# One bank of y sums kept open across the turn from the forward to the reversed pass

## The chip, the core and the metric

The kernel runs on one core of a Trainium2 chip. The metric is the device time of one launch in microseconds. Five engines share the work: TensorE (PE, matmuls into PSUM), VectorE (DVE), ScalarE (ACT), GpSimd (POOL) and SyncE (SP), which here only issues DMAs. Each runs its own instruction stream in order, and they wait for each other by semaphores.

## The reference, cut to what matters

Input x has the shape (4, 96, 48, 48). Layer 0 (a window attention with eight best keys and a small feed-forward part) is not touched. Layer 1 is a selective scan in four directions over the 2304 pixels, for 192 channels and 16 states:

```python
xs  = jnp.stack([xf, xf[..., ::-1], xt, xt[..., ::-1]], axis=1)   # rows, rows reversed, columns, columns reversed
...
phi = jnp.exp(-jnp.cumsum(dA, axis=3))
h   = phi * jnp.cumsum(dbx / (phi + 1e-12), axis=3)
y   = jnp.einsum('bkdln,bknl->bkdl', h, c) + Ds[None, :, :, None]
y1 = y[:, 0]
y2 = y[:, 1, :, ::-1]
...
ys = (y1 + y2 + y3 + y4).reshape(Bs, E, Hs, Ws)
```

So y at a pixel is a sum over 16 states and four directions. A layer norm, a gate and three convolutions follow.

## The kernel before, in words

A loop of four turns (the batches) holds everything. In each turn come layer 0, then layer 1's preparation, then the scan stage, then norm, gate and convolutions.

The scan stage. The 192 channels in two layouts (rows and columns of the image) make three groups g of 128 partitions: g = 0 is channels 0 to 127 by rows, g = 1 the same by columns, g = 2 the last 64 channels by rows in the lower partitions and by columns in the upper. Each group has a forward and a reversed pass, six passes q in all. A pass has three pieces of 768 columns, so there are 18 runs r = 3q + i, and a run has 16 states n. `piece_at(r)` gives the columns: a forward pass goes through 0, 768, 1536, a reversed one through 1536, 768, 0. The last piece of a forward pass (r = 2, 8, 14) and the first of the reversed pass behind it (r = 3, 9, 15) are therefore the same 768 columns.

For each t = 16r + n:
- ACT makes the decay (`decay`, L727, into ring A of 12 buffers) and the guard (`guard`, L741, ring G). A decay waits until the matmul of t - 11 has read its buffer. For runs with a successor ACT also saves the last column (L739).
- POOL multiplies the guard by delta*x (L506) and, three states later, for 10 of 16 states the scan's result by the C row (L521). C rows come to POOL by DMA (SP).
- PE spreads the B row over the partitions (`broadcast`, L1044, into a pair of PSUM banks), the C rows for the other 6 states too, and adds the product of t - 3 to the y sum with an identity matrix (`add_y`, L1071: 2 matmuls of 512 and 256 columns, fp32).
- DVE multiplies with B (`times_b`, L1393), scans (L1407) and, for 6 of 16 states, multiplies with C (L1417).

In between, delta of the next run is made: PE's product, ACT's raw_dt (L657) and softplus pieces, a product of POOL, and DVE's `log1p` (L1328), `dlt` (L1333) and `cumsum` (L1343) at the states 2, 3 and 4. They share the PSUM banks of C with the C rows.

The y sum. Banks 0 and 1 hold the sum over the 16 states of one run. `add_y` opens it with start at n = 0 and closes it with stop at n = 15. `y_run(r - 1)` empties it on DVE at state 3 (Y_AT) of run r, ahead of `dlt`. The first `add_y` of run r comes in PE's order after the broadcast of state 5 and waits for the semaphore y_out. There are 18 emptyings a batch. In a forward pass the sum goes to YS (L1364, a copy), for g = 1 with the earlier result of XS[0] added (L1361, which reads XS[0] with a stride). In the reversed pass YS and the bank go to XS[0] (g = 0, L1368; g = 1, L1371, which writes with a stride) or to RD (g = 2, L1374 for the lower 64 rows, L1377 for the upper with a strided write).

Of the kernel before, what the change touches and what calls it, by code (L numbers as in the profile page):

```python
# [31 lines left out]
NSTATE = 16  # L32
# [15 lines left out]
PC = L // 3  # L48
PC_CUTS = [(0, 512), (512, PC - 512)]
RUNS = 3 * QS  # L50
# [9 lines left out]
LAG, LEAD, Y_AT = 3, 3, 3  # L60
# [60 lines left out]
def build(nc, x, pack, back, xpw, masks, maskq, sels, out):  # L121
    f32, bf16 = mybir.dt.float32, mybir.dt.bfloat16
    ALU, ACT, AX = mybir.AluOpType, mybir.ActivationFunctionType, mybir.AxisListType

    with ExitStack() as ctx:
        def sb(name, shape, dt=f32):
            return ctx.enter_context(nc.sbuf_tensor(name, shape, dt))

        def sig(name, per=1):
            return Signal(ctx, nc, name, per)  # L130
# [8 lines left out]
        XS = [sb(f"scan_input_{g}", [128, L]) for g in range(3)]  # L139
        PBC = sb("b_c_split_rows", [96, 4, L], bf16)  # L140
        RD = sb("dt_and_c_rows", [128, L])
# [15 lines left out]
        def u(at, width=L, rows=128):  # L157
            return U[0:rows, at:at + width]

        def two_banks(bank):  # L160

            return PS[:, bank:bank + 2, :].rearrange("p a n -> p (a n)")[:, 0:PC]
# [13 lines left out]
        def piece_at(r):  # L176

            q, i = divmod(r, 3)
            return (2 - i if q % 2 else i) * PC
# [41 lines left out]
        def small(k, rows=C, n=1):  # L221
            return SM[0:rows, k:k + n]
# [4 lines left out]
        S1, B1C, S2, B2C, DSUM = 84, 87, 90, 93, 96  # L227
# [7 lines left out]
        at = 6 * L  # L235
# [23 lines left out]
        A = [(RING + k) * PC for k in range(RING)]  # L259
# [59 lines left out]
        ch_dve, ch_pool = sig("c_h_vector", RUNS * len(BY_DVE)), sig("c_h_gpsimd", RUNS * len(BY_POOL))  # L319
        c_saved, c_rest_saved = sig("first_c_rows_in_dram", 16), sig("other_c_rows_in_dram", 16)  # L320
        c_ring = [sig(f"c_ring_{k}", 32 * RUNS * len(BY_POOL) // CRING) for k in range(CRING)]
        y_out = sig("y_run_out", RUNS)
        dev_psum, yd_ready, ysq_ready, yvar_psum, yvar_ln, yinv, yunit = (sig(n, p) for n, p in (
            ("y_dev_psum", 4), ("y_dev", 4), ("y_dev2", 4), ("y_var", 2), ("y_var_ln", 2), ("y_inv", 2),
            ("y_unit", 4)))
        y_low = sig("y_run_low_rows", 3)
# [20 lines left out]
        def by_dve(t):  # L347

            r, n = divmod(t, NSTATE)
            return r * len(BY_DVE) + BY_DVE.index(n)  # L350

        def product(b, t):

            if t % NSTATE in BY_POOL:
                return ch_pool.sem, ch_pool.at(b, by_pool(t) + 1)
            return ch_dve.sem, ch_dve.at(b, by_dve(t) + 1)
# [5 lines left out]
        def saved(b, t):  # L362

            q, rest = divmod(t, 3 * NSTATE)
            return carried.sem, carried.at(b, q * 2 * NSTATE + rest + 1)

        def ring(at, t):

            return U[:, at[t % RING]:at[t % RING] + PC]
# [467 lines left out]
        def _(pe):  # L837
# [34 lines left out]
            with pe.Fori(0, BATCH) as b:  # L872
# [188 lines left out]
                def add_y(t):  # L1061

                    r, n = divmod(t, NSTATE)
                    pe.wait_ge(*product(b, t))
                    if t == 0:
                        pe.wait_ge(r1_ready.sem, r1_ready.at(b))
                        pe.wait_ge(c_rows_ready.sem, c_rows_ready.at(b))
                    if n == 0 and r >= 1:
                        pe.wait_ge(y_out.sem, y_out.at(b, r))
                    for c0, cw in PC_CUTS:  # L1070
                        last = mm(PS[:, Y_BANK + c0 // 512, 0:cw], ident,  # L1071
                                  ring(A, t)[:, c0:c0 + cw], start=(n == 0), stop=(n == NSTATE - 1),
                                  skip_group_check=True)
                    last.then_inc(y_added.sem, 1)

                for t in range(PIECES):
                    r, n = divmod(t, NSTATE)
# [11 lines left out]
                    if t >= LAG:  # L1089
                        add_y(t - LAG)  # L1090
# [66 lines left out]
        def _(dve):  # L1157
            v = nc.vector
# [31 lines left out]
            with dve.Fori(0, BATCH) as b:  # L1190
# [38 lines left out]
                for t in range(TILES + 2):  # L1229
                    r = t - 2  # L1230
# [85 lines left out]
                def split_lo(k):  # L1316

                    dve.wait_ge(mid_ready.sem, mid_ready.at(b, k + 1))
                    v.tensor_tensor(LO[:, third(k)], u(R1[k], PC), MID[:, third(k)], ALU.subtract)\
                        .then_inc(lo_ready.sem, 1)  # L1320
# [25 lines left out]
                def turned_piece(ap, at):  # L1346

                    return ap.rearrange("p (h w) -> p w h", w=W)[:, at // H:(at + PC) // H, :]

                def by_column(ap):  # L1350
                    return ap.rearrange("p (w h) -> p w h", h=H)

                def y_run(r):


                    at, g, bank = piece_at(r), r // 6, two_banks(Y_BANK)
                    dve.wait_ge(y_added.sem, y_added.at(b, (r + 1) * NSTATE))
                    if r // 3 % 2 == 0:
                        if g == 1:
                            dve.wait_ge(y_out.sem, y_out.at(b, 6))  # L1360
                            v.tensor_tensor(by_column(u(YS + at, PC)), turned_piece(XS[0], at), by_column(bank),  # L1361
                                            ALU.add).then_inc(y_out.sem, 1)
                        else:
                            v.tensor_copy(u(YS + at, PC), bank).then_inc(y_out.sem, 1)  # L1364
                    else:
                        dve.wait_ge(y_out.sem, y_out.at(b, 3 * (r // 3)))
                        if g == 0:
                            v.scalar_tensor_tensor(out=XS[0][:, at:at + PC], in0=u(YS + at, PC), scalar=small(DSUM, 128),  # L1368
                                                   in1=bank, op0=ALU.add, op1=ALU.add).then_inc(y_out.sem, 1)
                        elif g == 1:  # L1370
                            v.tensor_tensor(turned_piece(XS[0], at), by_column(u(YS + at, PC)), by_column(bank),  # L1371
                                            ALU.add).then_inc(y_out.sem, 1)
                        else:
                            v.scalar_tensor_tensor(out=RD[0:64, at:at + PC], in0=u(YS + at, PC, 64),  # L1374
                                                   scalar=small(DSUM + 1, 64), in1=bank[0:64], op0=ALU.add,
                                                   op1=ALU.add).then_inc(y_low.sem, 1)
                            v.tensor_tensor(turned_piece(RD[64:128, :], at), by_column(U[64:128, YS + at:YS + at + PC]),  # L1377
                                            by_column(bank[64:128]), ALU.add).then_inc(y_out.sem, 1)
# [9 lines left out]
                def times_b(t):  # L1388

                    vk = two_banks(V_BANK[t % 2])  # L1390
                    dve.wait_ge(gu_ready.sem, gu_ready.at(b, t + 1))
                    dve.wait_ge(b_full.sem, b_full.at(b, t + 1))
                    v.tensor_tensor(vk, ring(G, t), vk, ALU.mult).then_inc(v_ready.sem, 1)  # L1393

                times_b(0)
                for r in range(RUNS):
                    q, i = divmod(r, 3)
                    for n in range(NSTATE):
                        t = r * NSTATE + n
                        gk, ak, vk = ring(G, t), ring(A, t), two_banks(V_BANK[t % 2])  # L1400

                        dve.wait_ge(v_ready.sem, v_ready.at(b, t + 1))
                        dve.wait_ge(a_ready.sem, a_ready.at(b, t + 1))
                        if i > 0:
                            dve.wait_ge(*saved(b, t - NSTATE))
                        hk, dk, wk = (gk[:, ::-1], ak[:, ::-1], vk[:, ::-1]) if q % 2 else (gk, ak, vk)
                        v.tensor_tensor_scan(hk, dk, wk, CARRY[:, n:n + 1] if i > 0 else 0.0, ALU.mult, ALU.add)\  # L1407
                            .then_inc(scanned.sem, 1)
                        if t + 1 < PIECES:
                            times_b(t + 1)  # L1410
                        if n == Y_AT and r >= 1:
                            y_run(r - 1)
                        if n in BY_DVE:

                            dve.wait_ge(scanned.sem, scanned.at(b, t + 1))
                            dve.wait_ge(c_full.sem, c_full.at(b, by_dve(t) + 1))
                            v.tensor_tensor(ak, gk, two_banks(C_BANK), ALU.mult).then_inc(ch_dve.sem, 1)  # L1417
                        if t == REST_AT:
                            split_rest(2, XP_BANK[2])
                        if t == REST_LO_AT:  # L1420
                            split_lo(2)
                        if r + 1 < RUNS and n == slot(r, FIRST_LOG1P_AT, LOG1P_AT):
                            log1p(r + 1)
                        if r + 1 < RUNS and n == slot(r, FIRST_DLT_AT, DLT_AT):
                            dlt(r + 1)
                        if r + 1 < RUNS and n == slot(r, FIRST_CUMSUM_AT, CUMSUM_AT):
                            cumsum(r + 1)
# [176 lines left out]
```

## Time and profile before

| | |
|---|---|
| time of three runs, us | 5177.25, 5194.95, 5195.29 (median 5194.95) |
| the profiled execution, us | 5184.79, its span 5182.9, granted TensorE clock 0.939 |
| busy in the span | DVE 85%, POOL 74%, PE 70%, ACT 69%, weight loads 33% |
| DMA | 307.58 MB, mean 59 GB/s |
| the scan stage of batch 0 | about 228 to 1177 us of the span, likewise in the others |

How to read it: the page's busy shares are means over the whole span. The slices in time show four like batches, each with a stretch in which DVE and POOL read 9 tenths (the scan stage) and a shorter one in which they read less. Columns of a timeline row are start, duration, engine, line, operation, output and inputs, and in brackets the idle time of the engine just before it and what ended it. A wait row gives engine, line and what it waited for, then us in total, times and the longest. Windows give the busy us of the engines in a stretch.

### The profile page before, as it was taken

The numbers are of one execution on the slowest core, as the hardware profiler recorded it, in microseconds if no ns is written. First come the engines' busy times: TensorE is split into PE (matmuls) and PEld (weight loads), VectorE is DVE, ScalarE is ACT, GpSimd is POOL, SyncE is SP. The second block draws the span as 40 slices with busy tenths as digits, with TensorE's granted clock in tenths as the row PEclk, the third lists the DMA queues.
The fourth block names the chain that finished last, engine by engine and source line by source line (L and its number), as shares of the span: only waits on it lengthen the run. The fifth ranks groups of instructions, "written<-read, shape, count | busy, mean of one in ns | idle before, by whom it ended". The sixth has DMA issues, their size and how long they took to land.

```text
span 5182.9 us, 52105 instructions
## 1 busy us (share of the span) xinstructions
PE 3605.8 (70%) x12336; PEld 1733.1 (33%) x12336; DVE 4418.9 (85%) x3917; ACT 3586.0 (69%) x4592; POOL 3814.7 (74%) x2252
## 2 busy tenths in 40 slices
PE   7766666668776666666877666666688766666668
PEld 4322222224532222222453222222245322222224
DVE  5599999995559999999555999999955699999995
ACT  4588878872558888886245888888624588888862
POOL 2299999991329999999133999999913399999981
PEclk9899999999889999999988999999998899999999
DMA  0122222220012222222002222222100222222210
GB/s 26 38 85 78 75 77 75 77 68 9 8 42 82 79 74 77 75 77 66 9 8 52 73 83 71 81 72 80 61 14 4 56 72 80 73 80 71 83 58 7
DMA packets 121678, 307.58 MB, mean 59 GB/s; under 512 B 24644, under 2 KB 25412, under 8 KB 120356
## 3 DMA queue, kind: packets, MB, share of 16 engines
q1 hardware_dynamic: 120900, 300.40, 18.8%
q10 hardware_dynamic: 448, 3.54, 0.2%
q8 instruction: 114, 1.87, 0.2%
q14 instruction: 216, 1.77, 0.1%
HBM read 290.87 MB, written 5.90 MB: 57 GB/s over the span
## 4 chain that ended last, share of the span: by engine, by line
issue 31%; DVE 24%; PE 23%; ACT 16%; POOL 5%; DVEq 1%; ACTq 1%; DMA 0%; POOLq 0%; SPq 0%
DVE work L1407 11%; PE psum L854 9%; DVE psum L1393 7%; ACT work L741 5%; ACT work L727 4%; PE psum L1071 3%; POOL work L506 3%; PE psum L1116 2%; POOL work L521 2%; ACT L727 2%; PE psum L917 2%; PE psum L1044 2%; PE psum L901 2%; DVE work L1295 1%; ACT small L739 1%
## 5 line engine op out<-in xcount | busy, mean ns | idle before, releaser
L506 POOL TENSOR_TENSOR work<-work 128x768 f32<-128x768 f32 x1152 | 2076.5, 1819 | 50.2 <-ACT work L741 50.2
L1071 PE MATMUL psum<-work,packed_weights 128*128 128x512 f32 (+1 forms) x4608 | 1793.6, 514 | 152.1 <-DVE work L1364 37.1
L1044 PE MATMUL psum<-b_c_split_rows,state_selectors 96*128 96x512 bf16 x3168 | 808.5, 340 | 1195.7 <-DVE work L1407 1115.8
L521 POOL TENSOR_TENSOR work<-work,c_rows_spread 128x768 f32<-128x768 f32 x720 | 1314.5, 1826 | 184.7 <-DVE work L1407 184.6
L727 ACT ACTIVATE work<-work,neg_a 128x768 f32<-128x768 f32 x1152 | 1010.0, 926 | 618.8 <-PE psum L1071 602.2
L1407 DVE TENSOR_TENSOR_SCAN work<-work,small,psum 128x768 f32<-128x768 f32 x768 | 1388.4, 1808 | 43.9 <-DVE psum L1393 1.9
L741 ACT ACTIVATE work<-work,small,neg_a 128x768 f32<-128x768 f32 x1152 | 1147.9, 1023 | 24.1
L1071 PEld LDWEIGHTS psum<-work,packed_weights 128*128 128x128 f32 x4608 | 828.9, 200 | 919.4 <-issue 763.6
L1393 DVE TENSOR_TENSOR psum<-work,psum 128x768 f32<-128x768 f32 x1152 | 1083.6, 941 | 34.1 <-POOL work L506 26.6
L1044 PEld LDWEIGHTS psum<-b_c_split_rows,state_selectors 96*128 96x128 bf16 x3168 | 201.5, 99 | 1778.0 <-DVE work L1407 1552.0
L1407 DVE TENSOR_TENSOR_SCAN work<-work,psum 128x768 f32<-128x768 f32 x384 | 671.1, 1748 | 14.6 <-ACT work L727 8.9
L1417 DVE TENSOR_TENSOR work<-work,psum 128x768 f32<-128x768 f32 x432 | 407.6, 944 | 15.4 <-PE psum L1044 15.4
L467 POOL COPY work<-work 96x128 f32<-96x128 f32 x72 | 20.6, 286 | 456.1 <-DVE work L1220 456.1
L488 POOL TENSOR_TENSOR work<-work 128x768 f32<-128x768 f32 x72 | 130.1, 1807 | 242.7 <-ACT work L678 242.7
L1295 DVE SCALAR_TENSOR_TENSOR work<-work,packed_weights 128x2304 f32<-128x2304 f32 (+1 forms) x120 | 247.1, 2059 | 4.2
L480 POOL TENSOR_TENSOR work<-work 128x560 f32<-128x560 f32 x72 | 98.4, 1367 | 194.1 <-ACT work L591 193.9
L854 PE MATMUL psum<-work,packed_weights 96*96 96x384 f32 (+1 forms) x432 | 188.7, 606 | 55.0 <-ACT work L568 19.2
L727 ACT ACT_TABLE_LOAD x144 | 184.8, 1283 | 2.6
L741 ACT ACT_TABLE_LOAD x144 | 184.8, 1283 | 2.5
L854 PE MATMUL psum<-work,back_weights 128*128 128x384 f32 (+1 forms) x432 | 151.0, 513 | 20.8 <-DVE work L1455 20.8
L739 ACT ACTIVATE small<-work 128x1 f32<-128x1 f32 x768 | 143.4, 187 | 25.4 <-DVE work L1343 25.4
L497 POOL TENSOR_TENSOR work<-work,scan_input 128x768 f32<-128x768 f32 x72 | 136.9, 1901 | 12.8 <-DVE work L1333 12.8
(170 smaller groups left out, 3659.6 us busy)
## 6 DMA issues: line engine op xcount, KB each, us to landing
c_rows_spread<-c_rows SPq DMA_DIRECT2D x1440, 192.0 KB, 3.3
scan_input<-in_x SPq DMA_DIRECT2D x4, 864.0 KB, 6.6
b_c_split_rows<-work SPq DMA_DIRECT2D x24, 144.0 KB, 2.7
out<-work ACTq DMA_DIRECT2D x4, 864.0 KB, 4.9
b_c_split_rows<-work SPq DMA_DIRECT2D x24, 96.0 KB, 2.2
c_rows<-dt_and_c_rows SPq DMA_DIRECT2D x4, 384.0 KB, 3.8
b_c_split_rows<-work SPq DMA_DIRECT2D x24, 48.0 KB, 1.9
packed_weights<-in_pack SPq DMA_DIRECT2D x1, 1140.0 KB
```

The lines of the kernel that those rows point to most:

```text
L506: nc.gpsimd.tensor_tensor(ring(G, t), ring(G, t), u(UX[r % 2], PC), ALU.mult)\
L521: nc.gpsimd.tensor_tensor(ring(A, t), ring(G, t), CR[:, k * PC:(k + 1) * PC], ALU.mult)\
L727: f(ring(A, t), u(DL[r % 2], PC), ACT.Exp, scale=NA[:, k:k + 1]).then_inc(a_ready.sem, 1)
L739: f(CARRY[:, m:m + 1], U[:, last:last + 1], ACT.Copy).then_inc(carried.sem, 1)
L741: f(ring(G, t), u(CS[r % 2], PC), ACT.Sigmoid, scale=NA[:, k:k + 1], bias=small(LNC, 128))\
L854: last = mm(PS[lo:lo + rows, c, 0:CH], lhs, rhs(c), start=(k == 0), stop=(k == len(lhs_rhs) - 1))
L1044: last = mm(PS[:, bank + c0 // 512, 0:cw], spread, PBC[:, 2 * which + s, at + c0:at + c0 + cw], start=True, stop=True)
L1071: last = mm(PS[:, Y_BANK + c0 // 512, 0:cw], ident, ring(A, t)[:, c0:c0 + cw], start=(n == 0), stop=(n == NSTATE - 1), skip_group_check=True)
L1295: v.scalar_tensor_tensor(out=image(acc), in0=src, scalar=wk, in1=image(acc), op0=ALU.mult, op1=ALU.add)\
L1393: v.tensor_tensor(vk, ring(G, t), vk, ALU.mult).then_inc(v_ready.sem, 1)
L1407: v.tensor_tensor_scan(hk, dk, wk, CARRY[:, n:n + 1] if i > 0 else 0.0, ALU.mult, ALU.add)\
L1417: v.tensor_tensor(ak, gk, two_banks(C_BANK), ALU.mult).then_inc(ch_dve.sem, 1)
```

## The change

In the joined runs (r = 2, 8, 14; `joined(r)` is r % 6 == 2) the bank is not emptied and not restarted: the following run adds its 16 terms to it, and one emptying takes all 32. `emptied(r)` counts the emptyings before run r for the waits on y_out. `y_run(2)`, `y_run(8)` and `y_run(14)` go; `y_run(3)`, `(9)` and `(15)` no longer read YS.

```diff
-        y_out = sig("y_run_out", RUNS)
+        y_out = sig("y_run_out", RUNS - 3)
...
+        def joined(r):
+
+            return r % 6 == 2
+
+        def emptied(r):
+
+            return sum(not joined(k) for k in range(r))
...
-                    if n == 0 and r >= 1:
-                        pe.wait_ge(y_out.sem, y_out.at(b, r))
+                    if n == 0 and r >= 1 and not joined(r - 1):
+                        pe.wait_ge(y_out.sem, y_out.at(b, emptied(r)))
                     for c0, cw in PC_CUTS:
                         last = mm(PS[:, Y_BANK + c0 // 512, 0:cw], ident,
-                                  ring(A, t)[:, c0:c0 + cw], start=(n == 0), stop=(n == NSTATE - 1),
+                                  ring(A, t)[:, c0:c0 + cw], start=(n == 0 and not (r >= 1 and joined(r - 1))),
+                                  stop=(n == NSTATE - 1 and not joined(r)),
                                   skip_group_check=True)
...
                         if g == 1:
-                            dve.wait_ge(y_out.sem, y_out.at(b, 6))
+                            dve.wait_ge(y_out.sem, y_out.at(b, emptied(6)))
...
+                    elif joined(r - 1):
+                        if g == 0:
+                            v.tensor_scalar(XS[0][:, at:at + PC], bank, small(DSUM, 128), None, ALU.add)\
+                                .then_inc(y_out.sem, 1)
+                        elif g == 1:
+                            dve.wait_ge(y_out.sem, y_out.at(b, emptied(6)))
+                            v.tensor_tensor(turned_piece(XS[0], at), turned_piece(XS[0], at), by_column(bank),
+                                            ALU.add).then_inc(y_out.sem, 1)
+                        else:
+                            v.tensor_scalar(RD[0:64, at:at + PC], bank[0:64], small(DSUM + 1, 64), None, ALU.add)\
+                                .then_inc(y_low.sem, 1)
+                            v.tensor_copy(turned_piece(RD[64:128, :], at), by_column(bank[64:128]))\
+                                .then_inc(y_out.sem, 1)
                     else:
-                        dve.wait_ge(y_out.sem, y_out.at(b, 3 * (r // 3)))
+                        dve.wait_ge(y_out.sem, y_out.at(b, emptied(3 * (r // 3))))
...
-                        if n == Y_AT and r >= 1:
+                        if n == Y_AT and r >= 1 and not joined(r - 1):
                             y_run(r - 1)
```

## Rows read from the trace of the kernel before

**Rows 1.** The page, part 1: busy time, share of the span, instructions.
```profile
PE 3605.8 (70%) x12336; PEld 1733.1 (33%) x12336; DVE 4418.9 (85%) x3917; ACT 3586.0 (69%) x4592; POOL 3814.7 (74%) x2252
```

**Rows 2.** Windows: busy us of PE, PEld, DVE, ACT, POOL; PE clock, DMA.
```profile
345.00:1160.00 815.00, 533.65 (x1747) 231.49 (x1746) 801.45 (x657) 658.56 (x833) 777.99 (x439) 0.96 0.24 76
...
397.00:448.30 51.30, 32.89 (x114) 14.31 (x113) 50.44 (x43) 41.91 (x52) 49.65 (x29) 1.00 0.25 76
...
1177.00:1521.00 344.00, 288.22 (x1087) 166.51 (x1086) 179.96 (x220) 142.11 (x192) 65.09 (x64) 0.90 0.06 16
```

**Rows 3.** Waits of DVE, then of POOL, from 345 to 1160 us.
```profile
DVE work L1417 <- PE psum L1044: 2.6, 5, 0.5
DVE work L1407 <- DVE psum L1393: 0.5, 1, 0.5
...
POOL work L521 <- DVE work L1407: 36.7, 33, 1.9
```

**Rows 4.** Timeline of DVE in run 3, state 3.
```profile
407.37 0.94 DVE L1393 TENSOR_TENSOR psum<-work,psum 128x768 f32<-128x768 f32 x1
408.22 0.94 DVE L1364 COPY work<-psum 128x768 f32<-128x768 f32 x1
409.08 0.94 DVE L1333 SCALAR_TENSOR_TENSOR work<-work,psum 128x768 f32<-128x768 f32 x1
```

**Rows 5.** Timeline of DVE in run 9, state 3.
```profile
720.72 1.48 DVE L1361 TENSOR_TENSOR work<-scan_input,psum 128x768 f32<-128x768 f32 x1
722.12 0.94 DVE L1333 SCALAR_TENSOR_TENSOR work<-work,psum 128x768 f32<-128x768 f32 x1
```

**Rows 6.** Groups by line: busy us, mean ns of one, idle before.
```profile
L1393 DVE TENSOR_TENSOR psum<-work,psum 128x768 f32<-128x768 f32 x1152 | 1083.6, 941 | 34.1 <-POOL work L506 26.6 <-PE psum L1044 7.5
...
L1364 DVE COPY work<-psum 128x768 f32<-128x768 f32 x24 | 22.7, 948 | 0.0
...
L1371 DVE TENSOR_TENSOR scan_input<-work,psum 128x768 f32<-128x768 f32 x12 | 17.8, 1482 | 0.0
L1361 DVE TENSOR_TENSOR work<-scan_input,psum 128x768 f32<-128x768 f32 x12 | 17.6, 1470 | 0.0
...
L1368 DVE SCALAR_TENSOR_TENSOR scan_input<-work,small,psum 128x768 f32<-128x768 f32 x12 | 12.0, 1003 | 0.0
```

**Rows 7.** Timeline of DVE in run 16, state 3.
```profile
1085.23 0.99 DVE L1374 SCALAR_TENSOR_TENSOR dt_and_c_rows<-work,small,psum 64x768 f32<-64x768 f32 x1
1086.25 1.49 DVE L1377 TENSOR_TENSOR dt_and_c_rows<-work,psum 64x768 f32<-64x768 f32 x1
1087.78 0.95 DVE L1333 SCALAR_TENSOR_TENSOR work<-work,psum 128x768 f32<-128x768 f32 x1
```

**Rows 8.** Timeline of PE in run 3: the first add_y.
```profile
409.31 1.53 PE L1071 MATMUL psum<-work,packed_weights 128*128 128x512 f32 x4 [1.30 <-DVE work L1364]
```

**Rows 9.** Timeline of DVE: first and last of the five waits, runs 3 and 15.
```profile
438.71 0.95 DVE L1417 TENSOR_TENSOR work<-work,psum 128x768 f32<-128x768 f32 x1 [0.53 <-PE psum L1044]
...
1064.01 0.95 DVE L1417 TENSOR_TENSOR work<-work,psum 128x768 f32<-128x768 f32 x1 [0.52 <-PE psum L1044]
```

**Rows 10.** Timelines of ACT and POOL in run 3.
```profile
421.16 0.94 ACT L727 ACTIVATE work<-work,neg_a 128x768 f32<-128x768 f32 x1 [2.44 <-PE psum L1071]
...
444.78 1.80 POOL L521 TENSOR_TENSOR work<-work,c_rows_spread 128x768 f32<-128x768 f32 x1 [1.65 <-DVE work L1407]
```

**Rows 11.** Timeline of DVE: last scan of batches 0 and 1, first of 1 and 2.
```profile
1175.56 1.81 DVE L1407 TENSOR_TENSOR_SCAN work<-work,small,psum 128x768 f32<-128x768 f32 x1
...
1521.75 1.75 DVE L1407 TENSOR_TENSOR_SCAN work<-work,psum 128x768 f32<-128x768 f32 x1 [2.22 <-ACT work L727]
...
2468.96 1.81 DVE L1407 TENSOR_TENSOR_SCAN work<-work,small,psum 128x768 f32<-128x768 f32 x1
...
2812.22 1.75 DVE L1407 TENSOR_TENSOR_SCAN work<-work,psum 128x768 f32<-128x768 f32 x1 [2.21 <-ACT work L727]
```

**Rows 12.** Waits of DVE over the whole execution.
```profile
DVE psum L1393 <- PE psum L1044: 7.5, 4, 2.0
```

## The prediction

> **What bounds the kernel now.** First the page's line of busy times, then the windows by stage. VectorE (DVE) is busy 85% of the span, GpSimd (POOL) 74%, TensorE (PE) and ScalarE (ACT) about 70% [rows 1]. That is an average over unlike stages. From the second run on (345 to 1160 us, batch 0) DVE is busy 801.5 of 815 us and POOL 778.0 [rows 2]. The other three batches show the same picture. The rest of the 815 us is mostly no waiting either: the waits of DVE in that stretch add up to 3.1 us, nearly all of it one wait of 0.53 us in five runs, for a matmul at L1044, and none for POOL; POOL in turn waits 36.7 us in 33 places for DVE's scans [rows 3]. So DVE sets the pace of this stage and POOL follows with some 2 us of air in a run of 52 us. A microsecond of DVE work taken out here comes off the end, as long as POOL, ACT and PE can follow. That is the question of this case.
>
> The emptying itself: y_run(r-1) stands at state 3 of the next run, between the product with B (L1393) and the step of delta (L1333). In run 3 that is the copy L1364 [rows 4]: nothing is idle before or behind it. What one DVE instruction costs here is not its duration but the distance of the starts, as the next one starts a little before the profile lets the last one end: 409.08 - 408.22 = 0.86 us for a copy of 0.94.
>
> **The change, part by part.** (a) *Removed, y_run(2) and y_run(14).* Both are the copy L1364, 0.86 us by the distance of starts [rows 4]. L1333, which follows, waits for L1328, one scan earlier, and was ready; the next scan waits for L1393, and L1333 still stands between them. So the gap closes whole: -1.72 us a batch.
>
> (b) *Removed, y_run(8).* L1361, an add that reads scan_input with a stride of 48 elements: starts at 720.72 and 722.12, so 1.40 us [rows 5]. -1.40 us a batch.
>
> (c) *Changed, y_run(3) and the lower rows of y_run(15).* Two scalar_tensor_tensor (L1368, and L1374 on 64 rows, 1.00 us each [rows 6, 7]) become tensor_scalar from PSUM. No row has that at 768 columns; the nearest is the copy of the same size from PSUM, 948 ns against 1003. I take 0.06 and 0.05 us of gain; the bounds are nothing and twice that. -0.11 us a batch.
>
> (d) *Changed, y_run(9).* L1371 read a dense YS and wrote scan_input with a stride; now it reads and writes scan_input with that stride, in place. One strided stream costs 0.53 us whichever side it is on: 1470 ns for the read (L1361), 1482 for the write (L1371), against 941 for a dense add of the same size that reads PSUM as well (L1393) [rows 6]. Both at once are in no row. If reading and writing run side by side it stays 1.48 us; if their costs add it is 2.0. I take the first, since the dense read, the PSUM read and the write already overlap in these rows (941 ns for 768 columns and three streams), and keep +0.53 as the upper end. The Trainium skill (SBUF — State Buffer, "Door 1: The DMA port swizzle") says that SBUF has lines of 16 bytes and that each access which crosses into a new line pays a penalty. That penalty is what L1361 and L1371 show, once each. Read as one penalty for each stream, the rule speaks against this part: 4 x 0.53 = 2.1 us less gain.
>
> (e) *Changed, upper rows of y_run(15).* An add with a strided write (1.49 us, distance 1.53) becomes a copy with the same strided write. The write is what made it long, so I take no gain; the lower end is the dense price, -0.54 us.
>
> (f) *PE.* The first add_y of a run waits for y_out; in run 3 PE stood 1.30 us for L1364 [rows 8]. That wait goes in runs 3, 9 and 15. PE is not the bound, and ACT's decays that need y_added are held by later matmuls, so it is worth nothing. The flags start and stop change no instruction, and the count of matmuls is the same. The waits of DVE for y_out are met long before. Nothing is moved past a DMA: SP's queue for the C rows waits for POOL's products alone. No wait is added.
>
> Sum for a batch: -1.72 - 1.40 - 0.11 = -3.23 us, with ends at -3.23 + 0.53 + 0.11 = -2.6 and -3.23 - 0.54 - 0.11 = -3.9. Times four batches: **-12.9 us**, from -10.4 to -15.5.
>
> **Can the others follow?** Joined runs are the first of a reversed pass (3, 9, 15), and it is exactly these, and 6 and 12, that hold the 0.53 us wait at state 12 [rows 9]. It is a chain through ACT: a decay of ACT starts at 421.16 after 2.44 us of waiting for an add_y [rows 10], then ACT works without a break until raw_dt, PE spreads the C row, DVE goes on at 438.71. The add_y that starts it follows DVE's scan of state 6, which is behind the removed instruction. So the start moves with DVE, and the wait stays 0.53 us. ACT's air ahead of it (2.44 us) is more than the 1.40 that it could be asked for. POOL in run 3 is busy 49.65 of 51.30 us [rows 2] and then waits 1.65 us for a scan [rows 10]. Of that the shift takes 0.86, or in run 9 1.40 of what it has there; no more than DVE gives. Late is then DVE, as before, and ACT at state 12 as before.
>
> **Rivals.** *Absorbed.* The wait at state 12 grows by what was taken out, as ACT's block turns out to hang on something ahead of the removed instruction. For it: the wait is there, in the very runs that are joined. Against: the 2.44 us of ACT idleness just ahead. All of (a) and (b) would be lost and -0.4 us left: no change, 5184 on the profile's base. Chance 0.10.
>
> *Clock between batches.* From the last scan of batch 0 to the first counted scan of batch 1 it takes 1521.75 - 1175.56 = 346.19 us, from batch 1 to 2 2812.22 - 2468.96 = 343.26 [rows 11], for the same work; the third stretch is like the first. Between the batches PE is busy 288 of 344 us at a granted clock of 0.90, a mix of its two levels, 2.4 and 1.2 GHz [rows 2]. My reading is that the moments at which the clock falls and rises lie differently against the work. A batch shorter by 3.2 us shifts them: each stretch may win or lose 2.9 us. The two long ones turned short give -18.8 in all, the short one turned long -10.0. The runs shown differ by 18 us among themselves, so more than that can happen in a single execution; the median hides most of it. Chance 0.12 for a gain clearly over 15 us by this, a third of it over 26 us. The Trainium skill (TensorE: Matmul & The Clock Gate, "What's actually happening") has the clock throttled by default and released by activity, with the point of change differing from run to run; the trace agrees as far as the granted clock of 0.90 shows both levels in this stretch.
>
> *Slower: the pause was a cushion.* While DVE empties the bank, PE, ACT and POOL gain 0.86 or 1.40 us on it. Without that, a broadcast of PE (L1044) could come late to L1393 in the run that follows. Where that happens now, it costs up to 2.0 us [rows 12]. One such wait in each of the joined runs gives 3 x 2.0 - 3.2 = +2.8 us a batch, +11 us in all: 5196 on the profile's base. It decides from 3.2 us of new waits a batch; to be over 0.5% slower it would need 9.7. Against: from run 2 on L1393 never waits [rows 3]. Chance 0.05.
>
> *The change does not do what it says*, with an emptying or wait left somewhere: 0.03, no change of time.
>
> **How the numbers follow.** The profiled execution took 5184.79 us (span 5182.9 and 1.9 around it). With -12.9 that is 5171.9. The median of the runs shown is 5194.95, on which it is 5182.0. Neither base is better, so I take the middle, **5177 us**, a gain of 0.25%. Range: the lowest run shown less the larger gain, 5177.25 - 15.5 = 5161.8, and the highest with the gain absorbed, 5195.3; widened a little down for the clock and cut a little up: 5159 to 5193. The forecast has 0.70, absorbed 0.10, clock 0.12, slower 0.05, no effect 0.03. Half a per cent (26 us) is about what can be told from no change. Faster by more: a third of 0.12 and a few hundredths of the forecast by noise, 0.08. Slower by more: 0.03. Within: 0.89.
>
> **What would show it.** In the profile after: L1364 16 times instead of 24; L1361 8 for 12; two new tensor_scalar and one copy a batch. In run 3 the distance from L1393 to L1333 at state 3 is 0.85 us where it was 1.71. The distance from the first scan of run 3 to that of run 4 falls by 0.86, run 9 by 1.40, run 15 by 0.86; if the wait at state 12 is 1.4 or more there, the gain was absorbed. The in-place add shows 1.48 if strided read and write overlap, 2.0 if they add. From scan to scan between the batches 346.2 or 343.3 us: what is outside tells the clock. The forecast is wrong if DVE waits anew for POOL or PE in runs 3 to 5, 9 to 11 or 15 to 17, by more than a microsecond a batch.

## The result and the profile after

The changed kernel takes 5180.16 us (median of 22 runs, 5164.62 to 5191.13) against 5194.65 us for the kernel before (22 runs, 5177.25 to 5201.6). The ratio is 0.9978 with a 95% interval of 0.9970 to 0.9986: 0.22% faster, 11 us, and "no change" (a ratio of 1) lies outside the interval. The two medians alone lie 14.5 us apart; single executions of either kernel spread over some 25 us. The forecast was 5177 us and a gain of 0.25%.

The profiled execution took 5179.73 us, its span is 5177.9. First the page's busy times, the line that answers to [rows 1]:

```profile
PE 3607.4 (70%) x12336; PEld 1733.5 (33%) x12336; DVE 4410.4 (85%) x3905; ACT 3586.7 (69%) x4592; POOL 3817.4 (74%) x2252
```

DVE has 12 instructions less, three a batch. The counts of the others are the same, and no share moves.

The scan stage is where the change lies. I measure it from the start of a batch's first scan to the end of its last. Timeline of DVE, batch 0, the kernel before (its last scan is in [rows 11]):

```profile
228.34 1.75 DVE L1407 TENSOR_TENSOR_SCAN work<-work,psum 128x768 f32<-128x768 f32 x1 [2.22 <-ACT work L727]
```

and the kernel after, first and last scan of batch 0 and first of batch 1:

```profile
233.03 1.75 DVE L1429 TENSOR_TENSOR_SCAN work<-work,psum 128x768 f32<-128x768 f32 x1 [2.21 <-ACT work L735]
...
1177.30 1.81 DVE L1429 TENSOR_TENSOR_SCAN work<-work,small,psum 128x768 f32<-128x768 f32 x1
...
1523.31 1.75 DVE L1429 TENSOR_TENSOR_SCAN work<-work,psum 128x768 f32<-128x768 f32 x1 [2.21 <-ACT work L735]
```

Before: 1175.56 + 1.81 - 228.34 = 949.03 us. After: 1177.30 + 1.81 - 233.03 = 946.08 us. That is 2.95 us less, and the four batches of one execution agree within 0.1 us. Four times 2.95 is 11.8 us, a ratio of 0.9977; the timed runs say 0.9978. The two profiled spans differ by 5.0 us only, because outside the stage the one of after was slower: 4.7 us up to its first scan, and 2.3 us in the three stretches between batches (346.0 us each, against 346.2, 343.3 and 346.2).

The same spot as in [rows 4], DVE in run 3, state 3:

```profile
412.08 0.94 DVE L1415 TENSOR_TENSOR psum<-work,psum 128x768 f32<-128x768 f32 x1
412.93 0.94 DVE L1342 SCALAR_TENSOR_TENSOR work<-work,psum 128x768 f32<-128x768 f32 x1
413.79 1.75 DVE L1429 TENSOR_TENSOR_SCAN work<-work,psum 128x768 f32<-128x768 f32 x1
...
442.56 0.95 DVE L1439 TENSOR_TENSOR work<-work,psum 128x768 f32<-128x768 f32 x1 [0.52 <-PE psum L1052]
```

From the product with B to the step of delta it is 0.85 us where it was 1.71, and the wait at state 12 is 0.52 us as before [rows 9]. ACT in the same run:

```profile
421.63 0.94 ACT L735 ACTIVATE work<-work,neg_a 128x768 f32<-128x768 f32 x1 [0.72 <-PE psum L1079]
...
425.01 0.94 ACT L735 ACTIVATE work<-work,neg_a 128x768 f32<-128x768 f32 x1 [2.44 <-PE psum L1079]
```

The decay that starts ACT's unbroken block again waited 2.44 us for an add_y [rows 10]: it moved with DVE. Windows of the same stretch and of run 3 (busy us of PE, PEld, DVE, ACT, POOL; clock; DMA), and then the waits of DVE and POOL there, to be read beside [rows 2, 3]:

```profile
345.00:1160.00 815.00, 532.73 (x1750) 231.10 (x1750) 801.27 (x656) 660.82 (x836) 781.08 (x441) 0.97 0.24 76
401.70:452.10 50.40, 32.61 (x114) 14.27 (x113) 49.59 (x42) 41.90 (x51) 49.65 (x29) 1.00 0.27 78
```

```profile
DVE work L1439 <- PE psum L1052: 2.6, 5, 0.5
DVE work L1429 <- DVE psum L1415: 0.5, 1, 0.5
...
POOL work L529 <- DVE work L1429: 33.8, 32, 1.9
```

DVE waits for nothing new. POOL waits for scans 33.8 us where it was 36.7, 2.9 us less. The stage starts 4.7 us later in this execution, so the two windows do not hold quite the same work; over the same work (349.75 to 1161.70 us here) it is 33.2. So POOL's waiting shrank by about what DVE gave up.

The distances from the first scan of a run to that of the next, batch 0, in us (worked out from the timelines; runs left out differ by 0.1 at most):

| run | before | after | difference |
|---|---|---|---|
| 3 | 51.29 | 50.44 | -0.85 |
| 6 | 51.36 | 51.71 | +0.35 |
| 8 | 52.87 | 52.52 | -0.35 |
| 9 | 51.83 | 50.44 | -1.39 |
| 10 | 52.61 | 52.73 | +0.12 |
| 15 | 51.29 | 50.43 | -0.86 |

The runs 6 and 8 hold one small thing that moved: the scan's wait of 0.48 us for the product ahead of it, which has a place in run 8 before, and stands at the first scan of run 7 after. It has no part in the sum.

The prices of the emptyings, groups by line (busy us, mean ns, idle before):

```profile
L1373 DVE COPY work<-psum 128x768 f32<-128x768 f32 x16 | 15.2, 948 | 0.0
...
L1370 DVE TENSOR_TENSOR work<-scan_input,psum 128x768 f32<-128x768 f32 x8 | 11.8, 1469 | 0.0
...
L1380 DVE TENSOR_TENSOR scan_input<-scan_input,psum 128x768 f32<-128x768 f32 x4 | 6.1, 1518 | 0.0
L1385 DVE COPY dt_and_c_rows<-psum 64x768 f32<-64x768 f32 x4 | 6.0, 1488 | 0.1
L1376 DVE TENSOR_SCALAR scan_input<-psum,small 128x768 f32<-128x768 f32 x4 | 4.0, 1007 | 0.0
L1383 DVE TENSOR_SCALAR dt_and_c_rows<-psum,small 64x768 f32<-64x768 f32 x4 | 4.0, 998 | 0.0
```

L1376 at 1007 ns is no faster than the scalar_tensor_tensor that it replaces (1003 in [rows 6]). L1380, strided on both sides, is 1518 against 1482. L1385 is as long as L1377 was (1.49 us in [rows 7]).

### The profile page after: what moved, and what is told of

It reads as the page before. It is cut to its first block, busy times and chain, and to the rows that moved or that the text cites. A ratio compares the mean times of both kernels' runs of the same rounds, so it can differ in the third digit from the quotient of the medians.

```text
span 5177.9 us, 52077 instructions
## 1 busy us (share of the span) xinstructions
PE 3607.4 (70%) x12336; PEld 1733.5 (33%) x12336; DVE 4410.4 (85%) x3905; ACT 3586.7 (69%) x4592; POOL 3817.4 (74%) x2252
## 4 chain that ended last, share of the span: by engine, by line
issue 31%; PE 23%; DVE 22%; ACT 18%; POOL 5%; ACTq 1%; DVEq 1%; DMA 0%; POOLq 0%; SPq 0%
DVE work L1429 10%; PE psum L862 9%; DVE psum L1415 6%; ACT work L749 5%; ACT work L735 5%; PE psum L1079 3%; POOL work L514 3%; PE psum L1125 2%; ACT L735 2%; POOL work L529 2%; PE psum L925 2%; ACT small L747 2%; PE psum L1052 2%; PE psum L909 2%; DVE work L1304 1%
```

## The experiments

My theory: the gain is the time of the three emptyings on DVE, passed on one for one. The rivals: it is PE's wait that goes away; it is the cheaper form of the changed emptyings, or the clock; or the gain holds only while it is small, as POOL or the chain through ACT to state 12 takes over. The length of the stage (first scan to the end of the last, batch 0) is the finer measure, as it repeats within 0.1 us between the batches of most executions (e3 and e4 are the exceptions, and say why below); the ratio is to the kernel before in the same session.

**e1: the emptyings put back, unread.**

```diff
-            return sum(not joined(k) for k in range(r))
+            return r
...
-                    if n == 0 and r >= 1 and not joined(r - 1):
+                    if n == 0 and r >= 1:
                         pe.wait_ge(y_out.sem, y_out.at(b, emptied(r)))
...
-                        if n == Y_AT and r >= 1 and not joined(r - 1):
+                        if n == Y_AT and r >= 1:
                             y_run(r - 1)
```

> The changed kernel with y_run(2), y_run(8) and y_run(14) put back where they were, PE's wait for them too. What they write is read by nobody (the sum of 32 terms goes on), so the result stays whole. My theory (the gain is DVE's time for the three emptyings and nothing else): the scan stage of a batch (first scan to the end of the last) goes from 946.1 us back to 946.1 + 3.1 = 949.2 us, the ratio to the kernel before is 1.000. Rival (the gain comes from elsewhere, from shorter sources of the changed emptyings or from the clock): the stage stays near 946 us and the ratio near 0.998.

The number of emptyings in y_out and the stop flag follow. Measured: the stage is 948.83 us, the ratio 1.0004 (0.9992 to 1.0016). The runs 3, 9 and 15 are longer than in the kernel after by 0.86, 1.38 and 0.87 us, the prices that the change took out. Timeline of DVE in run 3:

```profile
414.12 0.95 DVE L1373 COPY work<-psum 128x768 f32<-128x768 f32 x1
414.98 0.94 DVE L1342 SCALAR_TENSOR_TENSOR work<-work,psum 128x768 f32<-128x768 f32 x1
```

With the copy back the time is back, though the sum has its 32 terms and the changed emptyings are the new ones. The stage is 0.4 us short of my 949.2; the wait of 0.48 us of a scan for its product, which costs a run 0.35 us, does not occur in this kernel.

**e2: PE's wait alone.**

```diff
+                    if n == 0 and r >= 1 and joined(r - 1):
+                        pe.wait_ge(dlt_ready.sem, dlt_ready.at(b, r + 2))
```

> The changed kernel, only that PE waits again at the first add_y of the runs 3, 9 and 15, now for the step of delta (dlt) that DVE does in the place of the emptying and that ends at about the same moment. DVE has no work more. My theory: PE's wait costs nothing, the stage stays at 946.1 us, ratio 0.998. Rival (PE's pause of 1.3 us, with the broadcasts behind it, was what cost time): the stage goes back to 949 us, ratio 1.000.

Measured: the stage is 946.12 us, the ratio 0.9975 (0.9963 to 0.9987). Timeline of PE in run 3:

```profile
410.44 1.53 PE L1081 MATMUL psum<-work,packed_weights 128*128 128x512 f32 x4 [1.30 <-DVE work L1344]
```

PE stands 1.30 us in each of the three runs. That is as long as in [rows 8]; only in run 9 the kernel before had more, 1.83 us. The stage does not notice. e1 put back DVE's instructions and PE's wait together, e2 the wait alone, and together they split the change: the DVE instructions carry all of it, PE's wait nothing.

**e3: three times the dose.** All nine forward emptyings are left out.

```diff
+        def forward(r):
+
+            return r // 3 % 2 == 0
...
-                        if n == Y_AT and r >= 1 and not joined(r - 1):
+                        if n == Y_AT and r >= 1 and not forward(r - 1):
                             y_run(r - 1)
```

> Leaves out all nine emptyings of the forward passes (six more than the change: 0, 1, 6, 7, 12, 13) with PE's waits for them; the sums of those pieces are lost, so y lacks the forward part there. Four copies of 0.86 us and two strided adds of 1.40 us are 6.24 us a batch. My theory (DVE sets the pace, one for one): the stage is 946.1 - 6.2 = 939.9 us, at most 0.1 us more as y_run(0) stands in run 1, where POOL is late; ratio 0.998 - 0.005 = 0.993. Rival (POOL with 49.7 of 50.4 us busy in a joined run takes over, or the wait of 0.5 us at state 12 grows): the stage loses less than 5 us and DVE shows new waits for POOL or PE in the runs 2, 7, 8, 13 or 14.

Measured: the stage is 941.38 us, 4.70 less than after where I had 6.24; the ratio is 0.9955 (0.9941 to 0.9970) where I had 0.993. The second dose does not come through whole. Runs 2, 7, 8 and 13 pass their full price (0.86, 1.39, 1.39, 0.87 us by the same distances). The missing 1.5 us are in three places. Run 1 gives 0.47 for 0.86 (my expectation allowed 0.1 of loss there). Run 3 is 0.41 longer, as its wait at state 12 has grown. And the 0.48 us wait of a scan occurs three times in place of one, in the runs 5, 11 and 14, 0.35 us each. The waits of DVE from run 2 on, and a row of PE in run 3:

```profile
DVE work L1443 <- PE psum L1056: 3.0, 5, 0.9
DVE work L1433 <- DVE psum L1419: 1.4, 3, 0.5
```

```profile
411.71 2.27 PE L1083 MATMUL psum<-work,packed_weights 128*128 128x512 f32 x4
...
418.45 1.46 PE L1083 MATMUL psum<-work,packed_weights 128*128 128x512 f32 x4
```

The add_y at 411.71 takes 2.27 us where others of its kind take 1.46. The granted clock of this run is 0.97, in the same run of after it is 1.00: the lower of the two levels (1.2 GHz) fell on this matmul. It is the add_y just ahead of the one that lets ACT's chain to state 12 go, and the wait at its end grew from 0.52 to 0.93 us. The runs 9 and 15 of this kernel have a granted clock of 1.00 and are as long as in after.

Run 1 shows the same within one execution. In batches 0 and 2 its wait at state 12 is 0.18 us, in batches 1 and 3 it is 0.64 us and run 1 gives nothing for its 0.86 (granted clock of run 1: 0.94 in batch 0, 0.88 in batch 1). The stage is 941.4 us in two of the batches and 941.8 to 941.9 in the others.

POOL did not take over in any run: from run 2 on there is no wait of DVE for it. So the rival is right in its sum (less than 5 us) and in one of its two mechanisms, the wait at state 12, though not in the runs that it named for new waits (2, 7, 8, 13 and 14); its other half, POOL, is not seen.

**e4: prices of the changed emptyings.**

```diff
-                            v.tensor_scalar(XS[0][:, at:at + PC], bank, small(DSUM, 128), None, ALU.add)\
+                            v.tensor_scalar(XS[0][:, at:at + PC], bank, 4.0, None, ALU.add)\
...
-                            v.tensor_tensor(turned_piece(XS[0], at), turned_piece(XS[0], at), by_column(bank),
-                                            ALU.add).then_inc(y_out.sem, 1)
+                            v.tensor_tensor(XS[0][:, at:at + PC], XS[0][:, at:at + PC], bank, ALU.add).then_inc(y_out.sem, 1)
...
-                            v.tensor_copy(turned_piece(RD[64:128, :], at), by_column(bank[64:128]))\
+                            v.tensor_copy(RD[64:128, at:at + PC], bank[64:128])\
```

> Prices of the changed emptyings. y_run(3) adds a constant instead of the per-partition sum of Ds, y_run(9) and the upper rows of y_run(15) are made dense; y therefore has wrong values in these pieces. The changed kernel has 1007, 1518 and 1488 ns. If reading the scalar by pointer costs the 59 ns over a copy, the first becomes 948 ns; if it is the arithmetic, it stays 1007. If the stride is all that makes the others long, they become 941 to 950 ns; if running in place costs too, the second stays over 1000 ns. The stage of a batch gets 0.54 + 0.54 us shorter: 945.0 us.

Measured, groups by line:

```profile
L1384 DVE COPY dt_and_c_rows<-psum 64x768 f32<-64x768 f32 x4 | 3.8, 961 | 0.1
L1376 DVE TENSOR_SCALAR scan_input<-psum 128x768 f32<-128x768 f32 x4 | 3.8, 948 | 0.0
L1380 DVE TENSOR_TENSOR scan_input<-scan_input,psum 128x768 f32<-128x768 f32 x4 | 3.8, 944 | 0.0
```

The scalar by pointer is worth the 59 ns: with a constant the instruction costs what a copy costs. Running in place costs nothing (944 ns dense). The stride is worth 0.53 us on one side and 0.57 on both. The stage is 945.17 us, 0.9 less than after, where 1.1 were expected. The rest is run 3, which is 0.16 us longer here in batch 0, 0.25 in batches 1 and 2, and not at all in batch 3 (e5 comes back to this). The kernel was timed once, so it has no ratio.

**e6: the chain to state 12.** The wait that neither kernel loses is tested by moving one step of ACT.

```diff
                     guards(0)
+                    if ahead and r >= 2:
+                        raw_dt(r + 1)
                     decays(0)
                     if ahead:
-                        if r >= 2:
-                            raw_dt(r + 1)
                         softplus_abs(r + 1)
```

> The changed kernel with one step of ACT moved: raw_dt goes ahead of the first four decays of a run instead of behind them, 3.4 us earlier. It tests what the wait of 0.52 us at state 12 (runs 3, 6, 9, 12, 15) hangs on. If it is the chain that I named (add_y, a decay, ACT without a break to raw_dt, PE's broadcast, DVE), the five waits are gone and the stage of a batch goes from 946.1 to 943.5 us, ratio 0.996. If it hangs on PE's product or on DVE itself, the waits stay and the stage is 946.1 us.

Measured: the stage is 942.92 us, the ratio 0.9943 (0.9927 to 0.9959). Timelines of ACT and DVE in run 3, and what is left of DVE's waits from run 2 on:

```profile
431.89 0.88 ACT L665 ACTIVATE work<-psum,packed_weights 128x768 f32<-128x768 f32 x1
432.79 1.28 ACT L735 ACT_TABLE_LOAD   x1
434.09 3.41 ACT L735 ACTIVATE work<-work,neg_a 128x768 f32<-128x768 f32 x4
...
437.48 0.94 DVE L1439 TENSOR_TENSOR work<-work,psum 128x768 f32<-128x768 f32 x1
```

```profile
DVE work L1429 <- DVE psum L1415: 0.5, 1, 0.5
```

All five waits are gone, and the runs 3, 6, 9, 12 and 15 are 0.63 us shorter each: 3.2 us a batch where I had 2.6, since I counted the idle time alone, 0.52 us, and not the distance of starts. So the wait hangs on when ACT gets to raw_dt, as the chain that I read out of the kernel before has it. That the chain starts at an add_y is read from the rows of ACT and PE, not from this edit.

**e5: the single-tensor emptyings on ACT.**

```diff
+        def by_act(r):
+
+            return r in (0, 1, 3, 12, 13, 15)
...
+                    def y_run_act(r):
+                        at, g, bank = piece_at(r), r // 6, two_banks(Y_BANK)
+                        act.wait_ge(y_added.sem, y_added.at(b, (r + 1) * NSTATE))
+                        if r // 3 % 2 == 0:
+                            f(u(YS + at, PC), bank, ACT.Copy).then_inc(y_out.sem, 1)
+                        elif g == 0:
+                            f(XS[0][:, at:at + PC], bank, ACT.Identity, bias=small(DSUM, 128)).then_inc(y_out.sem, 1)
...
                     guards(1)
+                    if by_act(r - 1):
+                        y_run_act(r - 1)
                     guards(2)
...
-                        if n == Y_AT and r >= 1 and not joined(r - 1):
+                        if n == Y_AT and r >= 1 and not joined(r - 1) and not by_act(r - 1):
                             y_run(r - 1)
```

> The changed kernel with the emptyings that have PSUM as their only tensor (y_run 0, 1, 3, 12, 13, 15) on ACT instead of DVE, between the second and the third block of guards. It tests whether it is DVE's time alone that counts. DVE loses 4 x 0.86 + 0.92 + 2.55 = 6.9 us a batch. Theory of DVE's pace: the stage goes from 946.1 to about 939.2 us, up to 1.5 us more where run 1 or a fall of the clock takes some back; ratio 0.993. Rival: ACT, 42 us busy of 52, is on the chain to state 12, so its extra 0.95 us comes back as DVE waits; the stage then loses less than 4 us.

Measured: the stage is 941.02 us, 5.06 less than after; the ratio is 0.9942 (0.9927 to 0.9957). That is neither the theory (939.2 to 940.7 us) nor the rival (less than 4 us gained). Where no chain is near, the full price arrives: run 2 is 0.86 us shorter, run 14 by 0.87, run 16 by 2.56. But run 3, which has nothing taken out beyond the change, is 0.35 us longer, run 9 by 0.26 and run 15 by 0.35; run 1 gives 0.04 us for its 0.86, and the runs 4 and 13 give 0.66 each for 0.92 and 0.86. Waits of DVE from run 2 on:

```profile
DVE work L1459 <- PE psum L1079: 3.7, 6, 0.9
```

The waits at state 12 have grown from 2.6 us together to 3.7, and run 4 has a small new one. So of the 6.9 us some 2.2 come back, 0.96 of it in the runs 3, 9 and 15, and 0.35 are won in run 6, as no scan waits for its product in this kernel. My rival put the loss on ACT's additional work, but ACT has no emptying in the runs 3, 9 and 15. PE shows what it is there, timeline of PE in these three:

```profile
418.83 2.36 PE L1106 MATMUL psum<-work,packed_weights 128*128 128x512 f32 x4
...
422.48 1.54 PE L1106 MATMUL psum<-work,packed_weights 128*128 128x512 f32 x4
...
729.83 2.75 PE L1106 MATMUL psum<-work,packed_weights 128*128 128x512 f32 x4
...
1040.09 2.40 PE L1106 MATMUL psum<-work,packed_weights 128*128 128x512 f32 x4
```

As in e3, an add_y takes 2.4 to 2.8 us for 1.46, at a granted clock of 0.97 in these runs where after has 1.00. The next add_y, which lets the chain go (422.48), then starts 3.65 us behind it and not 3.37, the distance of the same two in the kernel after:

```profile
420.14 1.46 PE L1079 MATMUL psum<-work,packed_weights 128*128 128x512 f32 x4
...
423.51 1.46 PE L1079 MATMUL psum<-work,packed_weights 128*128 128x512 f32 x4
```

The three runs are longer by the same amount in all four batches.

That it is the clock, and not the edit, can be told within one kernel. In e4 the fall of the clock stands in run 3 in the batches 0 to 2 and is missing in batch 3. Windows of run 3 in the batches 1 and 3 of e4, then its slow or normal add_y and the wait at state 12:

```profile
1696.60:1747.28 50.68, 35.52 (x114) 15.81 (x113) 49.58 (x41) 41.90 (x52) 49.65 (x29) 0.93 0.26 78
4274.16:4324.59 50.43, 32.64 (x114) 14.29 (x113) 49.58 (x41) 41.89 (x52) 49.64 (x28) 1.00 0.26 79
```

```profile
1715.28 2.77 PE L1079 MATMUL psum<-work,packed_weights 128*128 128x512 f32 x4
...
4292.56 1.46 PE L1079 MATMUL psum<-work,packed_weights 128*128 128x512 f32 x4
```

```profile
1737.66 0.95 DVE L1438 TENSOR_TENSOR work<-work,psum 128x768 f32<-128x768 f32 x1 [0.77 <-PE psum L1052]
...
4314.98 0.95 DVE L1438 TENSOR_TENSOR work<-work,psum 128x768 f32<-128x768 f32 x1 [0.52 <-PE psum L1052]
```

Same program, same execution, DVE busy for the same 49.58 us: with the fall the add_y takes 2.77 us for 1.46, the wait is 0.77 for 0.52, and the run is 0.25 us longer. e2 has it too: in batch 1 run 3 waits 0.68 us, in the other three 0.52 or 0.53. And the fall costs only by way of this chain: in e6, whose raw_dt comes early, it stands in the runs 9 and 15 (add_y of 2.77 and 2.75 us, granted clock 0.97), and they take 49.80 and 49.81 us, as run 3 does without it (49.80).

That the rarer emptyings shift PE's idle time, and with it the falls of the clock, is my reading; it was not tried. In run 1 the C row of state 12 is late by 0.60 us, and there an emptying does stand on ACT ahead of raw_dt, as in the runs 4 and 13 (the runs 2, 14 and 16 have one too and pass their full price). For these three the rival stands: ACT's additional work and the clock were not told apart.

**e7: both together.**

> Both: the emptyings with one tensor on ACT and raw_dt earlier. If the two are independent, the stage is 946.1 - 2.6 - 6.9 = 936.6 us and up to 1.5 us more, ratio 0.991. If POOL takes over (49.7 us of work in a run of 50.4, less 0.5), POOL stops waiting for scans in the joined runs and DVE waits for it: stage over 938.5 us.

Measured: the stage is 935.72 us, 10.36 less than after, and the ratio is 0.9887 (0.9868 to 0.9906), 5139.85 us in the median of 5 runs against 5193.35 for the kernel before. The two are not independent, and in the good direction: alone they give 3.16 and 5.06, 8.2 together, and side by side 10.4. With raw_dt out of the way DVE waits for nobody from run 2 on, and what was taken from it arrives nearly in full: 3.16 + 6.9 us, and the 0.48 us wait of a scan, worth 0.35 us, is not in this kernel. Run 1 too gives 0.75 us now. The granted clock of the runs 3, 9 and 15 is 1.00 here, so e7 by itself does not say which of the two freed them; e6 does. The only wait between DVE and POOL from run 2 on is POOL's:

```profile
POOL work L540 <- DVE work L1449: 23.4, 23, 1.9
```

That is still 23 us of air (345 to 1150 us). This is the fastest version of the study; the edits are those of e5 and e6 together.

## Why the prediction held, and where it was off

**The bound.** DVE sets the pace of the scan stage, as forecast: e1 gives the time back with DVE's instructions, e2 shows that PE's wait is worth nothing, as step (f) had it.

**(a) and (b), the removed emptyings.** Forecast -0.86, -1.40 and -0.86 us; the runs 3, 9 and 15 are shorter by 0.85, 1.39 and 0.86. The distance of starts was the right price, not the duration (0.95 and 1.47).

**(c), tensor_scalar from PSUM.** This term was mis-sized: 0.11 us a batch of gain, measured none, 1007 against 1003 ns. I took the copy as the nearest row and missed what the pointer to the scalar costs, 59 ns in e4. The bound "nothing" held.

**(d), strided on both sides.** I took no cost and kept 0.53 us as the end. L1380 costs 36 ns more, and run 10 is 0.12 us longer. The two strides overlap nearly whole. The Trainium skill (SBUF — State Buffer, "Door 1: The DMA port swizzle") has each access that crosses to a new line pay a penalty. In this trace one strided stream costs 0.53 us and two cost 0.57 (e4), so the penalties of the two streams hardly add.

**(e), the strided copy.** 1488 ns, as taken; the stride is all of its excess, since it is 961 dense in e4.

**The sum.** -12.9 us forecast. By the stage it is -11.8 us: 0.44 us of the difference are term (c), 0.48 are the 0.12 us of run 10 in four batches. The forecast of 5177 us stands 3 us under the median of 5180.16. That it is so near is in part luck. Its base, the middle between a profiled execution and a median of three, is 5189.9 us, 5 us under the median of the 22 runs before; the 12.9 us taken off are 1.1 us more than the stage shows and 1.6 us less than the two medians lie apart. On the median of three alone I had 5182.0. The stage, not the 5177, is what bears the mechanism out.

**Can the others follow.** The wait at state 12 stayed 0.52 us in the joined runs and ACT's start moved with DVE, as written. POOL's waiting shrank by about what DVE gave. The rival "absorbed" did not come true at this dose. At three times the dose (e3) and with the emptyings on ACT (e5) it did in part: in the runs 1 and 3 of e3 and 3, 9 and 15 of e5, where an add_y at the lower clock level held up the chain, in the runs 1, 4 and 13 of e5 by that or by ACT's emptyings.

**The clock between batches.** In the profiled execution the stretches cost 2.3 us together, as the short one became long; I had priced that at 2.9. The 4.7 us ahead of the first scan were in none of my cases, and the timed runs, taken together, show neither.

**Slower by a lost cushion.** DVE has no new wait for PE or POOL after the change. This did not happen.

## What to carry to other kernels

When one engine sets the pace, price an instruction that goes by the distance from its start to the next start, and look at the run around it for a wait. Here the wait did not grow with the first saving, as the start of its chain moved with DVE. But a chain over other engines that already ends late has no slack: one slow add_y on PE, at the lower clock level, went straight through to DVE. Such a chain can be worth more than its own wait: with the 0.5 us waits gone, a second saving came through nearly whole. And measure a small gain on the stage that holds it, where a stretch repeats to 0.1 us, before trusting a difference of two spans.

## What I had not expected

The stretches outside the scan stage vary more than the change is worth. In nine profiled executions, all with the same work between the batches, the distance from last to first scan goes from 340.48 to 351.00 us, and the first scan starts between 225.9 and 234.4 us. Windows of the shortest (in e4) and the longest (in e5):

```profile
3764.95:4105.43 340.48, 283.51 (x1094) 166.07 (x1092) 181.59 (x220) 142.86 (x193) 66.75 (x65) 0.91 0.06 16
```

```profile
1171.84:1522.84 351.00, 295.34 (x1094) 171.21 (x1092) 181.59 (x220) 142.86 (x193) 66.71 (x65) 0.88 0.06 15
```

Every engine has nearly the same count and busy time, but for PE and its weight loads: PE has 295.3 us at a granted clock of 0.88 against 283.5 at 0.91. So it goes with the clock, and 10.5 us of distance with 11.8 us of PE's time. What moves the falls of the clock from one execution to the next was not tried.

The 0.48 us wait of a scan for its product has a fixed place in each kernel, the same in all batches, and moves, vanishes or triples with the program (one before and after, none in e1, three in e3). The traces say where it stands. Number DVE's records of batch 0 from the start of the program, beginning with 0 and counting its waits for semaphores too. The late scan is then number 1215 in the kernel before, 1087 after, and 959, 1599 and 1855 in e3: each time 63 more than a multiple of 128, and each time directly behind its product. In the nine kernels there are eight such scans from run 2 on, and all eight are late by 0.36 us; no scan with another number is. So the place goes with the number of DVE instructions ahead of it. What causes it is not shown.
